# The power-of-two pattern of a softmax group in the second of its eight steps instead of the third, with the last attention output rounded in step 9 instead of 10

**Profiler page.** How to read it: one execution, slowest core, us unless ns; L and a number is a source line. 1 busy time by engine, 2 the same in 40 slices (tenths; PEclk the granted TensorE clock), 3 DMA queues, 4 the chain that set the end, 5 groups by cost and what they waited for, 6 DMA issues and landing times.

```text
span 586.1 us, 7825 instructions; the slowest of 8 cores (578.2 to 586.1 us)
## 1 busy us (share of the span) xinstructions
PE 426.3 (73%) x2460; PEld 282.1 (48%) x2460; DVE 446.5 (76%) x726; ACT 395.0 (67%) x764; POOL 180.7 (31%) x189
## 2 busy tenths in 40 slices
PE   1359144348331779999669799985979998789996
PEld 1124012124121447666446476653657775557775
DVE  6836998988998869989985979899868855743442
ACT  1058466678652789999749699984877875446662
POOL 1350892957566310305042003154020401300000
PEclk9999999999655699999879799997988999899998
DMA  6410631111300042111000512310054240047310
GB/s 157 111 43 2 201 107 54 55 54 55 93 1 0 0 114 66 54 43 41 13 1 20 124 55 54 55 43 0 1 106 85 62 82 14 1 108 117 74 50 20
DMA packets 24693, 34.22 MB, mean 58 GB/s; under 512 B 5770, under 2 KB 22090, under 8 KB 24522
## 3 DMA queue, kind: packets, MB, share of 16 engines
q1 hardware_dynamic: 23596, 33.46, 22.7%
q10 hardware_dynamic: 1056, 0.26, 0.2%
HBM read 32.42 MB, written 1.28 MB: 57 GB/s over the span
## 4 chain that ended last, share of the span: by engine, by line
PE 35%; DVE 33%; ACT 12%; issue 11%; DMA 5%; POOL 1%; SPq 0%; DVEq 0%; ACTq 0%; POOLq 0%
PE bank L614 17%; PE bank L643 10%; DVE q L1009 4%; DVE ee L1152 3%; DVE rsum L1160 3%; DVE pat L1178 3%; DMA lring<-w_rows 3%; DVE pf L1009 2%; DVE th L1009 2%; ACT ee L810 2%; DVE rmax L1126 2%; ACT ai L796 2%; PE bank L686 1%; DVE uring L1277 1%; ACT ai L824 1%
## 5 line engine op out<-in xcount | busy, mean ns | idle before, releaser
L643 PE MATMUL bank<-w,uring 128*128 128x192 f32 x576 | 114.9, 339 | 0.0
L643 PEld LDWEIGHTS bank<-w,uring 128*128 128x128 f32 x576 | 101.5, 199 | 7.6 <-issue 1.7
L614 PE MATMUL bank<-tT,w1h 128*128 128x384 f16 x384 | 98.5, 340 | 5.4 <-ACT lring L785 2.6
L926 POOL TENSOR_SCALAR ee<-ee,rs 128x187 f32<-128x187 f32 x96 | 55.5, 596 | 151.8 <-DVE rs L1164 151.7
L614 PE MATMUL bank<-tT,w1l 128*128 128x384 f16 x384 | 97.9, 338 | 0.0
L1281 DVE SCALAR_TENSOR_TENSOR uring<-lring,uring 128x384 f32<-128x384 f32 x96 | 55.0, 573 | 30.0 <-ACT lring L787 22.1
L785 ACT ACTIVATE lring<-bank,lift 128x384 f32<-128x384 f32 x96 | 55.5, 578 | 28.8 <-PE bank L614 21.6
L614 PE MATMUL bank<-tT,w1hR 128*128 128x384 f16 x192 | 65.0, 338 | 0.0
L704 ACT ACTIVATE uring<-bank 128x384 f32<-128x384 f32 x96 | 46.4, 483 | 24.6 <-PE bank L614 24.5
L787 ACT ACTIVATE lring<-lring,roof 128x384 f32<-128x384 f32 x96 | 59.1, 615 | 3.1
L796 ACT ACTIVATE ai<-ai,nmax 128x187 f16<-128x187 f16 x144 | 51.6, 440 | 10.7 <-DVE nmax L1009 10.7
(11 more groups left out here) (181 smaller groups left out, 811.1 us busy)
## 6 DMA issues: line engine op xcount, KB each, us to landing
lring<-w_rows SPq DMA_DIRECT2D x96, 96.0 KB, 4.1
wring<-w_rows SPq DMA_DIRECT2D x96, 96.0 KB, 3.6
lring<-in_w SPq DMA_DIRECT2D x4, 768.0 KB, 4.7
uring<-in_w SPq DMA_DIRECT2D x4, 768.0 KB, 4.7
w<-in_w SPq DMA_DIRECT2D x1, 2304.0 KB, 9.8
x<-in_x SPq DMA_DIRECT2D x8, 192.0 KB
ee<-in_wqk SPq DMA_DIRECT2D x1, 960.0 KB, 7.2
out<-res SPq DMA_DIRECT2D x8, 96.0 KB
```

Of the source, the lines that this page charges most:

```text
L614: last = mm(ps[:, 0:COLS], w[:, col:col + 128], T[:, j, :], start=n == 0, stop=n == 4)
L643: last = mm(o, slot_cols(u[t3 % RING][:, :], s), w2[:, t3, :], start=False, stop=t3 == TILES - 1, skip_group_check=True)
L926: last = G.tensor_scalar(ee[:, i, :], ee[:, i, :], rs4[:, i:i + 1], 1.0, ALU.mult, ALU.mult)
```

**Old kernel.**

| what | before |
|---|---|
| median of 3 runs | 587.68 us (585.62 to 590.28) |
| profiled execution, its own time | 587.95 us |
| its span, slowest core | 586.1 us (cores 578.2 to 586.1) |
| PE busy | 426.3 us (73%) |
| DVE busy | 446.5 us (76%) |
| ACT busy | 395.0 us (67%) |
| POOL busy | 180.7 us (31%) |
| chain that ended last | PE 35%, DVE 33%, ACT 12%, issue 11%, DMA 5% |

**Computes.**

```python
h = tok_pool(x, tok_w)                                    # 187 tokens of 192 channels
h = h + attn(layernorm(h)); h = h + experts(layernorm(h))
# attn: 12 heads of 16; q, k, v and outputs rounded to 8-bit grids (fq_act)
def log_int_softmax(x, scale):
    x_int = x / scale; x_int = x_int - max(x_int)
    x_int = maximum(x_int, 30 * x0_int)
    q = floor(x_int / x0_int); r = x_int - x0_int * q
    exp_int = maximum(floor((r * (r + b_int) + c_int) * exp2(30 - q)), 0)
    ratio = round(sum(exp_int) / maximum(exp_int, 1))
    ...                                                   # nearest power of two of ratio
    return exp2(-big)                                     # 0 where big >= 16
# experts: rmsnorm, gate, top 4 of 16, swiglu with limits, all 16 computed and weighted
```

**Modification.** The pattern of all groups is done in the step with `t % 8 == 1`, and the last of a block's three attention outputs in step 9.

```diff
-                    if t in (2, 10) and runs(k - 1):
-                        attention_out(k - 1, 1 + t // 10)
+                    if t in (2, 9) and runs(k - 1):
+                        attention_out(k - 1, 1 + t // 9)
                     if t == 14 and runs(k - 1):
                         c_top(k - 1)
-                    for part, when, at in ((softmax_max, 0, front_at), (softmax_power, 2, back_at),
+                    for part, when, at in ((softmax_max, 0, front_at), (softmax_power, 1, back_at),
                                            (softmax_quotient, 4, front_at), (softmax_exp, 6, front_at)):
```

**After the run.** The kernel now needs 2.8% more time.

| what | before | after |
|---|---|---|
| median | 587.83 us (4 runs, 585.62 to 590.28) | 604.3 us (4 runs, 600.47 to 607.91) |
| ratio, 95% interval | 1 | 1.0279 (1.0224 to 1.0334): slower |
| profiled execution, its own time | 587.95 us | 604.75 us |
| its cores' spans | 578.2 to 586.1 us, median 581.9 | 593.9 to 603.0 us, median 597.9 |

The change costs 16.5 us. The variants further down were timed later, beside fresh runs of the kernel before, whose median was 589.7 us beside the first four and 588.1 us beside the last two; a ratio is estimated against those runs and is not the plain quotient of two medians. In some executions the cores of one die run longer at a lower granted clock, so all medians and ratios are of the other executions, and of "waiters first", whose profile was taken in such an execution, only stage lengths are read.

A forecast was written before the change was run, and what follows sets the result against it. VectorE was taken to lead before the expert tiles; once they run, no engine has room (TensorE 29.84, ScalarE 29.80 of 31 us). 587.7 + 9.2 + 2.3 - 4.3 = 594.9 us, lowered to 594, range 583 to 600.

The forecast's parts named there:

- Block sums: Pattern in step 17 precedes the finished block's sum in step 18; TensorE starts 4.6 us later, twice: 9.2 us lost.
- Rounding of the fifth q/k piece in body 3: At step 2 the rounding comes after the pattern, so ScalarE overwrites that piece later: about 2.3 us lost, in one block.
- Rounding the last attention output one step earlier: In step 9 TensorE projects earlier but then waits longer for the norm behind VectorE's same passes: nothing gained.
- Early gaps: Before the expert tiles, the pattern fills VectorE's 1.84 and 3.52 us gaps if GpSimd's scaling is done: 1.8 and 2.5 us gained.
- late start: Part of a late start may be taken up by later waits, so likeliest time 594 us, below the 594.9 us sum.

The follow-up runs named there:

- waiters first: The changed kernel, with block sum (step 17) and fifth q/k piece's rounding (step 1) ahead of the pattern in bodies 2 and 3: 591.11 us, ratio 1.0008.

**Why the prediction had the sign and two costs right, and the early stage and the range wrong.**

The change moves VectorE's 4.6 us pattern one step earlier for each of the twelve softmax groups, and VectorE runs its program in order. The main cause of the 16.5 us that it costs (587.83 to 604.3 us, ratio 1.0279) is that in two steps the pattern now stands ahead of the sum of a finished block, for which TensorE is already waiting: with those two patterns alone moved, the kernel took 599.6 us (ratio 1.0144), and with the block sum and the rounding of a q/k piece put back ahead of the pattern, and all patterns still early, 591.1 us (ratio 1.0008), where the kernel before, timed beside both, took 589.7 us.

- **Block sums, forecast 9.2 us (TensorE starts the next block's products 4.6 us later, twice): right.** TensorE's wait for the sum grew from 2.3 to 6.9 us and from 2.2 to 6.8 us (medians of eight cores), 4.6 us each time. The stages from the maximum to the next exponential around the two sums grew by 5.4 and 4.2 us, 9.6 together.
- **Rounding of the fifth q/k piece in body 3, forecast 2.3 us, and almost nothing in body 2: right.** ScalarE waited 2.41 us in body 3 to overwrite that piece, 0.61 us in body 2, and the stage in body 3 grew by 2.8 us. The forecast called 365.6 us the start of VectorE's read; by its own rows that is the read's end (360.57 + 4.64 + 0.35), which is what ScalarE waits for, so the 2.3 us come out right. With only the patterns of this step moved, in bodies 2 to 4, the ratio was 1.0062.
- **Rounding the last attention output one step earlier, worth nothing: right alone, incomplete together.** Alone it gave 1.0001. With the early patterns it is needed: with the patterns of bodies 0 and 1 moved and it left in its old step, the early stage (first pattern to the residual sum of block 0) grew by 4.1 us instead of 1.9, since TensorE's projection and the residual then waited behind the pattern.
- **Early gaps, forecast 4.3 us gained: the step that failed.** "The pattern can now fill both gaps", said the forecast of two idle gaps of VectorE, 1.84 us before an attention output and 3.52 us before a rounding, and it counted 1.8 and 2.5 us. The early stage ended 1.9 us later than before, a miss of 6.2 us in two parts.
  - *The gaps hardly filled: 0.6 us gained up to the fourth group's exponential, 3.7 us short.* The pattern needs GpSimd's scaling, and VectorE waited 1.16 us for it at each gap; the forecast, whose 2.5 of 3.52 us leaves room for such a wait at the second gap, counted the first one in full. Passes at the new places took longer: 1.79 us instead of 0.37 for the rounding behind the first gap, 7.16 instead of 5.15 for the pattern at the second, with GpSimd at work beside them. From the first pattern to the third group's exponential the four kernels with early patterns in body 0 took 47.4 us and the four others 46.2, before the second gap is reached.
  - *The long exponential pass, a loss of 2.5 us that the forecast lacked.* It priced ScalarE's wait for the fifth q/k piece in bodies 2 and 3 and left it out in body 1, where it was longest, 4.6 us. Behind this wait ScalarE's chunk of the expert weights slid, GpSimd's with it, and VectorE's exponential under it took 6.56 us in place of 2.55; up to the residual sum 2.5 of these 4.0 us were left. With the chunk moved forward the pass was back at 2.55 us, but the stage shrank by only 1.4 us, as other passes then lay under the chunk; it still was 0.5 us longer than before.
  - With only the early patterns moved, and the output rounding in its old step, the kernel was not 4.3 us faster but slower (ratio 1.0052).
- **The range.** The sum of 594.9 us was shaved to 594 "since part of a late start may be taken up by later waits". No late start was taken up. The 9.4 us between 594.9 and 604.3 are 6.2 us of the early stage, 0.9 us of the two costs above, and 2.3 us for which there is no shown cause: of these, 1.9 us lie in the stretches outside the early stage, the two sum stages and the rounding stage (0.2 us before the ninth group's maximum, 0.7 between the tenth group's exponential and the twelfth's maximum, 1.0 behind the twelfth's exponential). The measurement's own interval is 6.5 us wide.

On the long pass of 6.56 us, the Trainium skill, "SBUF — State Buffer", section "Who interferes with whom", says that VectorE and GpSimd share one pair of ports to SBUF, that a VectorE instruction with two inputs in SBUF contends with a GpSimd instruction that reads SBUF, and that the one that comes later is blocked whole, not slowed. This case's trace agrees: the exponential pass started at 152.44 us while GpSimd was at work, took 6.56 us, and ended 2.35 us after GpSimd's run of instructions had reached 156.65, close to its own 2.55 us. It was held over three GpSimd instructions in a row, and GpSimd's next instruction took 3.94 us in place of 1.81.

**What to carry to other kernels.**

Moving a long pass earlier on an engine that runs in order delays everything that it jumps over, by its whole length where the engine has no gap to absorb it: list what stands in between, and for each item who waits for it, in every phase of the kernel and not only in the one that is being looked at. If an item in between already has a waiter in the trace, put that item first; here two such swaps took back nearly all of a 2.8% loss. A gap on one engine is worth filling only if what is pushed out of the way, and the work of other engines behind it, has room to land, and only for as long as the moved pass need not wait there itself: here 1.16 us of each gap stayed idle.

**What the runs showed of the hardware that was not expected.**

- A VectorE pass of 2.55 us with two SBUF inputs took 6.55 to 6.57 us on all eight cores when a run of GpSimd instructions was under way at its start, in three kernels that share the early patterns; short one-input passes took longer too where GpSimd was at work (0.26 and 1.58 us for the same pass, 0.87 and 2.18 us, 0.37 and 1.79 us). Taking GpSimd's chunk away from one pass moved the delay to others.
- The mean granted TensorE clock did not go with the time. From 59 to 190 us it differed between cores of one execution of the kernel before, 0.50 to 0.86, with VectorE's busy time at 119.0 us on all of them; over the whole of that execution the core with 0.916 had the longest span, 586.1 us, and the one with 0.821 the shortest, 578.2. After the wait for the block sum it stood at 0.57 (330 to 334 us) before the change and at 0.50 (336.3 to 340 us) after it, near the lower of its two levels (1.2 of 2.4 GHz); it is 1.00 from 338 to 346 us before the change, and from 344 to 352 us after it.
